# A column of ones in K's product with x, and the rounding of weights moved between stages

### Which function is being tuned?

```python
xn  = layernorm(x)
Q, K, V = split(xn @ W_in.T + b_in);  Q, K = rope(Q), rope(K)
A   = sum over tokens of (K / |K|) * V
s   = (A * Q) @ W_out.T + b_out + xn
ffn = ((silu((xn @ q8(gate_w)) * gate_s) * ((xn @ q8(up_w)) * up_s)) @ q8(down_w)) * down_s
out = x + s * silu(ffn)
```

### What does the change do?

The first two of x's halves get two columns more (`XW = D + 2`): ones beside the high half, zeros beside the low half. `gram` multiplies with the columns 1 to 512, that is without x's first feature and with the column of ones. As each row of the normalised x sums to zero, V's weights less their first column (`centre_wv`) give the same sum; V's bias stands in the last column of `wv`. `add_k`, `sum_tokens` and `take_tokens` go; `bound_a` is what is left of the last. Six blocks more are rounded in the K steps and fewer later; the sums "a", "f1", "f2" and "o" and two of the `scale_down` calls stand earlier. K's halves have three buffers in place of four.

```diff
-NKH = 4
+NKH = 3
+XW = D + 2
-ROUND_K = [0, 0, 0, 0, 0, 0, 0, 1, 1, 1, 0, 1, 1, 1, 1, 1]
+ROUND_K = [0, 0, 0, 0, 0, 0, 1, 1, 1, 1, 0, 2, 2, 2, 2, 2]
 ROUND_POST = [2, 2]
-ROUND_GU = [2, 0, 2, 2, 2, 2, 2, 0, 2, 0, 2, 0]
-ROUND_Q = [0, 2, 0, 2]
-ROUND_END = [4]
+ROUND_GU = [2, 0, 0, 2, 2, 0, 2, 0, 2, 2, 2, 0]
+ROUND_Q = [2, 0, 2, 0]
-UP_K = [0, 0, 0, 0, 0, 0, 1, 1, 1, 1, 0, 1, 1, 1, 1, 2]
-UP_POST = [2, 2, 0, 0]
-UP_GU = [1, 1, 2, 2, 2, 2, 0, 2, 0, 2, 0, 0]
-UP_Q = [1] * KC
-UP_END = [4]
+UP_K = [0, 0, 0, 0, 0, 1, 1, 1, 1, 1, 1, 1, 1, 2, 2, 2]
+UP_POST = [2, 2, 1, 1]
+UP_GU = [1, 1, 2, 0, 1, 1, 1, 1, 2, 2, 2, 0]
+UP_Q = [2, 0, 0, 0]
...
-        xn_hl = fu_flat[:, 0:NX * 2 * D].rearrange("p (n h e) -> p n h e", n=NX, h=2)
+        xn_one = fu_flat[:, 0:NX * 2 * XW].rearrange("p (n h e) -> p n h e", n=NX, h=2)
+        xn_hl = xn_one[:, :, :, 0:D]
...
-        SUMS = ["k", "q", "f0", "tokens", "a", "f1", "f2", "o"]
+        SUMS = ["k", "q", "f0", "a", "f1", "f2", "o"]
...
+            pool.memset(xn_one[:, :, 0, D:XW], 1.0).then_inc(consts_ready, 1)
+            pool.memset(xn_one[:, :, 1, D:XW], 0.0).then_inc(consts_ready, 1)
...
                         if j == 0:
                             scale_up(blocks_of(UP, NT + KC + IB + m))
-                            if m == 1:
-                                scale_down(0)
+                            if 1 <= m <= 2:
+                                scale_down(m - 1)
                 if j == 0:
-                    scale_up(blocks_of(UP, NT + KC + IB + KC))
                     for k in range(KC):
                         sum_squares("o", k)
-                    scale_down(1)
                     scale_down(2)
...
-            def add_k(t):
+            def centre_wv(m):
+                if m == 0:
...
+                    dve.tensor_scalar(wv[:, :, D], bv[:, :], 1.0, None, ALU.mult).then_inc(wv_ready, 1)
+                dve.tensor_scalar(wv[:, m, 1:D], wv[:, m, 1:D], wv[:, m, 0:1], None, ALU.subtract)\
+                    .then_inc(wv_ready, 1)
...
+            def bound_a():
                 dve.wait_ge(gram_taken, B * KC)
...
                 then(dve.tensor_reduce(a_max[:, :], asum[:, :, :], AX_X, ALU.max, apply_absolute_value=True))
                 dve.tensor_tensor(a_max2[:, :], a_max[:, :], a_max[:, :], ALU.mult).then_inc(a_max_ready, 1)
...
                     if j == 0:
-                        if i == 0:
-                            take_tokens()
+                        if i == 1:
+                            scale_a()
                         if i == 2:
-                            scale_a()
-                        if i == 3:
                             ffn_scale(1)
+                        if i == 4:
+                            add_squares("f2")
                         quantise(blocks_of(ROUND, POST + i))
-                        if i == 2:
-                            add_squares("f1")
-                        if i == 6:
-                            add_squares("f2")
...
             ffn_scale(0)
             take_gram(1)
+            bound_a()
+            add_squares("f1")
...
-                    products(ring_b[m][:, :], [(hi, xn_hl[:, t % NX, 0, :]), (hi, xn_hl[:, t % NX, 1, :]),
-                                               (lo, xn_hl[:, t % NX, 0, :])], first, end).then_inc(gram_full, 1)
+                    x_hi, x_lo = xn_one[:, t % NX, 0, 1:D + 1], xn_one[:, t % NX, 1, 1:D + 1]
+                    products(ring_b[m][:, :], [(hi, x_hi), (hi, x_lo), (lo, x_hi)], first, end).then_inc(gram_full, 1)
...
-                    if j == 0 and i == 2:
+                    if j == 0 and i == 0:
                         sum_partitions("a")
-                    if j == 0 and i == 3:
+                    if j == 0 and i == 1:
                         sum_partitions("f1")
-                    if j == 0 and i == 7:
+                    if j == 0 and i == 5:
                         sum_partitions("f2")
...
-                    if j == 0 and end == IB:
+                    if j == 0 and first == IPP:
                         sum_partitions("o")
...
-            sum_tokens()
```

More of the change, by code:

```diff
@@ L52 @@
 EARLY = 3
-ROUND_K = [0, 0, 0, 0, 0, 0, 0, 1, 1, 1, 0, 1, 1, 1, 1, 1]
+ROUND_K = [0, 0, 0, 0, 0, 0, 1, 1, 1, 1, 0, 2, 2, 2, 2, 2]
 ROUND_POST = [2, 2]
-ROUND_GU = [2, 0, 2, 2, 2, 2, 2, 0, 2, 0, 2, 0]
-ROUND_Q = [0, 2, 0, 2]
-ROUND_END = [4]
+ROUND_GU = [2, 0, 0, 2, 2, 0, 2, 0, 2, 2, 2, 0]
+ROUND_Q = [2, 0, 2, 0]
 POST = NT + len(ROUND_POST)
-ROUND = ROUND_K + ROUND_POST + ROUND_GU + ROUND_Q + ROUND_END
-UP_K = [0, 0, 0, 0, 0, 0, 1, 1, 1, 1, 0, 1, 1, 1, 1, 2]
-UP_POST = [2, 2, 0, 0]
-UP_GU = [1, 1, 2, 2, 2, 2, 0, 2, 0, 2, 0, 0]
-UP_Q = [1] * KC
-UP_END = [4]
-UP = UP_K + UP_POST + UP_GU + UP_Q + UP_END
+ROUND = ROUND_K + ROUND_POST + ROUND_GU + ROUND_Q
+UP_K = [0, 0, 0, 0, 0, 1, 1, 1, 1, 1, 1, 1, 1, 2, 2, 2]
+UP_POST = [2, 2, 1, 1]
+UP_GU = [1, 1, 2, 0, 1, 1, 1, 1, 2, 2, 2, 0]
+UP_Q = [2, 0, 0, 0]
+UP = UP_K + UP_POST + UP_GU + UP_Q
 def blocks_of(counts, step):
@@ L111, in build @@
         wo_lo = sb("wo_lo", [P, KC, D], F16)
-        wv = sb("wv", [P, KC, D])
+        wv = sb("wv", [P, KC, D + 1])
         raw = sb("raw", [P, NRAW, KC, D])
@@ L149, in build @@
         fu_flat = fu.rearrange("p h i c -> p (h i c)")
-        xn_hl = fu_flat[:, 0:NX * 2 * D].rearrange("p (n h e) -> p n h e", n=NX, h=2)
-        k_hl = fu_flat[:, NX * 2 * D:(NX + NKH) * 2 * D].rearrange("p (n h e) -> p n h e", n=NKH, h=2)
+        xn_one = fu_flat[:, 0:NX * 2 * XW].rearrange("p (n h e) -> p n h e", n=NX, h=2)
+        xn_hl = xn_one[:, :, :, 0:D]
+        k_hl = fu_flat[:, NX * 2 * XW:NX * 2 * XW + NKH * 2 * D].rearrange("p (n h e) -> p n h e", n=NKH, h=2)
         work = sb("work", [P, 4, CH])
@@ L158, in build @@
         qtmp = sb("qtmp", [P, 2, CH])
-        k_sum = sb("k_sum", [P, B, D])
         square = sb("square", [P, D], BF16)
@@ L187, in build @@
         scl = sb("scl", [P, 9])
-        a_raw = sb("a_raw", [P, B, KC])
         asum = sb("asum", [P, B, KC])
@@ L241, in build @@
         k_rotated = sem("k_rotated")
-        k_added = sem("k_added")
+        wv_ready = sem("wv_ready")
         k_hi_ready = sem("k_hi_ready")
@@ L398, in _ @@
             load_x(9)
-            sp.dma_start(wv[:, :, :], w_v.rearrange("(m p) e -> p m e", p=P)).then_inc(wv_landed, 16)
+            sp.dma_start(wv[:, :, 0:D], w_v.rearrange("(m p) e -> p m e", p=P)).then_inc(wv_landed, 16)
             for t in range(10, NT):
@@ L475, in rotate_k @@
                     if t >= 2:
-                        pool.wait_ge(k_added, t - 1)
+                        pool.wait_ge(k_lo_ready, t - 1)
                 pool.wait_ge(k_ready, t + 1)
@@ L912, in take_k, with k_low @@
                 if t >= NK:
-                    dve.wait_ge(k_added, t - NK + 1)
+                    dve.wait_ge(k_lo_ready, t - NK + 1)
                 dve.scalar_tensor_tensor(kk[:, t % NK, :], ring_a[a % NA][:, :], inv[:, SC["k"]:SC["k"] + 1],
                                          bk_row[:, :], ALU.mult, ALU.add).then_inc(k_ready, 1)
-            def add_k(t):
-                b, k = t // TPB, kk[:, t % NK, :]
+            def centre_wv(m):
+                if m == 0:
+                    dve.wait_ge(wv_landed, 16)
+                    dve.wait_ge(small_landed, 16 * 4)
+                    dve.tensor_scalar(wv[:, :, D], bv[:, :], 1.0, None, ALU.mult).then_inc(wv_ready, 1)
+                dve.tensor_scalar(wv[:, m, 1:D], wv[:, m, 1:D], wv[:, m, 0:1], None, ALU.subtract)\
+                    .then_inc(wv_ready, 1)
+            def k_low(t):
                 dve.wait_ge(k_rotated, 2 * (t + 1))
                 dve.wait_ge(krn_ready, t + 1)
[L922 to L929, removed]
                 dve.wait_ge(k_hi_ready, t + 1)
@@ L936, in take_gram @@
                 if b == 0:
-                    dve.wait_ge(wv_landed, 16)
+                    dve.wait_ge(wv_ready, KC + 1)
                 for m in range(KC):
                     dve.wait_ge(gram_full, KC * ((b + 1) * TPB - 1) + m + 1)
[L940 to L945, removed]
+                    dve.scalar_tensor_tensor(ring_b[m][:, :], ring_b[m][:, :], 1.0, wv[:, m, 1:D + 1], ALU.mult,
+                                             ALU.mult, accum_out=asum[:, b, m:m + 1]).then_inc(gram_taken, 1)
+            def bound_a():
                 dve.wait_ge(gram_taken, B * KC)
[L947 to L954, removed]
                 then(dve.tensor_reduce(a_max[:, :], asum[:, :, :], AX_X, ALU.max, apply_absolute_value=True))
@@ L1096, in _ @@
                     k_low(0)
-                    add_k(0)
             take_k(EARLY)
@@ L1101, in _ @@
             k_low(EARLY - 2)
-            add_k(EARLY - 2)
             xn_low(EARLY + LAG)
@@ L1111, in _ @@
                 k_low(t - 2)
-                add_k(t - 2)
+                if TPB - 2 <= t < TPB - 2 + KC:
+                    centre_wv(t - TPB + 2)
                 if t == 5:
@@ L1125, in _ @@
             k_low(NT - 2)
```

(5 more changed lines are left out.)

### What did one profiled run look like?

One profiled execution on the slowest core, in us unless ns is written; L12 is line 12 of the kernel. 1 busy time (PEld: TensorE's weight loads), 2 busy tenths in 40 slices (PEclk: granted clock), 3 DMA queues, 4 the chain that ended last, 5 costly groups with the idle time before them and its releaser, 6 DMA issues.

```text
span 449.3 us, 5808 instructions
## 1 busy us (share of the span) xinstructions
PE 430.4 (96%) x2082; PEld 200.1 (45%) x2090; DVE 252.2 (56%) x401; ACT 214.7 (48%) x396; POOL 181.7 (40%) x206
## 2 busy tenths in 40 slices
PE   2989999999979999899999999999999999999997
PEld 1444444444534444344444444444444444444444
DVE  5986999999678976664355101534630134354215
ACT  5677988966377648560343331034434101353410
POOL 2688888898342347344000280310008212000651
PEclk9999999999998999999999999999999999999999
DMA  7592100713304311205000000220000014000002
GB/s 282 188 345 78 48 23 1 234 42 147 95 1 147 135 52 44 67 28 186 0 1 1 1 0 1 98 88 1 1 1 0 0 28 160 1 0 1 1 0 96
DMA packets 15581, 29.50 MB, mean 66 GB/s; under 512 B 1728, under 2 KB 1984, under 8 KB 15552
## 3 DMA queue, kind: packets, MB, share of 16 engines
q1 hardware_dynamic: 15552, 29.12, 19.0%
HBM read 24.92 MB, written 4.19 MB: 65 GB/s over the span
## 4 chain that ended last, share of the span: by engine, by line
PE 63%; ACT 2%; DVE 1%; issue 1%; DVEq 0%; ACTq 0%
PE ring_b L1227 24%; PE ring_a L1227 21%; PE ring_b L1310 9%; PE ring_b L1309 8%; DVE msum L899 1%; ACT yy L604 1%; ACT wd L620 1%; ACT wo_hi L591 1%; DVE wd L903 0%; PE sums L1211 0%; DVE yy L1067 0%; DVE yy L1071 0%; DVE wu L903 0%; DVE ssqp L805 0%; DVEq L898 0%
## 5 line engine op out<-in xcount | busy, mean ns | idle before, releaser
L667 ACT ACTIVATE work<-ring_a,ngs 128x512 f32<-128x512 f32 x48 | 33.0, 687 | 114.9 <-PE ring_a L1227 114.8
L1227 PE MATMUL ring_a<-xt_hi,wg 128*128 128x512 f16 x192 | 73.7, 384 | 0.0
L1227 PE MATMUL ring_a<-xt_lo,wg 128*128 128x512 f16 x192 | 73.6, 384 | 0.0
L1310 PE MATMUL ring_b<-wd,fu 128*128 128x512 bf16 x192 | 72.8, 379 | 0.4
L1227 PE MATMUL ring_b<-xt_hi,wu 128*128 128x512 f16 x192 | 72.8, 379 | 0.0
L1227 PE MATMUL ring_b<-xt_lo,wu 128*128 128x512 f16 x192 | 72.8, 379 | 0.0
L1309 PE MATMUL ring_b<-wd,fu 128*128 128x512 bf16 x184 | 69.7, 379 | 1.5 <-ACT wd L620 1.5
L1003 DVE TENSOR_TENSOR fu<-work,fu 128x512 f16<-128x512 f32 x36 | 24.9, 693 | 63.8 <-ACT fu L673 63.8
L1038 DVE TENSOR_TENSOR raw<-ring_b,ds_row 128x512 f32<-128x512 f32 x16 | 10.9, 690 | 70.4 <-PE ring_b L1310 70.4
L1227 PE MATMUL ring_b<-fu 128*128 128x512 f16 x192 | 44.1, 379 | 0.9 <-DVE fu L931 0.9
L500 POOL TENSOR_TENSOR qtmp<-x_in,cosf 128x512 f32<-128x512 f32 x4 | 5.6, 1398 | 94.1 <-ACT x_in L646 94.1
(11 more groups left out here) (143 smaller groups left out, 769.9 us busy)
## 6 DMA issues: line engine op xcount, KB each, us to landing
x_in<-x SPq DMA_DIRECT2D x16, 256.0 KB, 2.9
raw<-x SPq DMA_DIRECT2D x16, 256.0 KB, 2.7
out<-yy SPq DMA_DIRECT2D x15, 256.0 KB, 2.1
raw<-gate_w SPq DMA_DIRECT2D x3, 1024.0 KB, 5.7
raw<-up_w SPq DMA_DIRECT2D x3, 1024.0 KB, 5.2
raw<-down_w SPq DMA_DIRECT2D x3, 1024.0 KB, 5.4
raw<-w_qk_t SPq DMA_DIRECT2D x4, 256.0 KB, 3.9
raw<-w_qk_t SPq DMA_DIRECT2D x1, 1024.0 KB, 5.2
```

Of the source, the lines that this page charges most:

```text
L667: nc.scalar.activation(silu_g[:, n % 2, :], ring_a[a % NA][:, :], ACT.Silu, scale=ngs[:, i:i + 1])\
L1227: last = pe.matmul(dst, lhs, rhs, start=start and n == 0, stop=stop and n == len(terms) - 1)
L1310: last = pe.matmul(dst[:, :], fu_lo[:, i, c:c + P], wd[:, i, :], start=False, stop=(i == IB - 1))
```

### How long did it take before?

| | |
|---|---|
| median of 3 runs | 453.59 us (451.71 to 453.99) |
| the profiled execution: its time, its span | 451.24 us, 449.3 us |
| TensorE matmul busy | 430.4 us (96% of the span) |
| VectorE busy | 252.2 us (56%) |
| ScalarE busy | 214.7 us (48%) |
| GpSimd busy | 181.7 us (40%) |

### Faster or slower?

The kernel now needs 0.68% less time.

The changed kernel takes 449.52 us (median of 7 runs, 449.03 to 449.96) where the kernel before took 453.59 us (7 runs beside it, 451.61 to 454.94). The ratio is 0.9932, with a 95% interval from 0.9914 to 0.995: 3.1 us less, between 2.3 and 3.9. The profiled execution took 449.72 us with a span of 447.9 us.

What follows compares the result with a forecast made beforehand. TensorE was taken to bound the kernel. Savings of 1.8 + 2.8 + 1.5 + 1.7 = 7.8 us, less 1.5 us of added time, gave 6.3 us: 453.6 to 447.3 us, range 443.5 to 450.8.

Steps and rivals of the forecast that it cites:

- token sums: K stage: sixteen float32 matmul records on TensorE, 1.84 us, replaced by the column of ones; all 1.8 us expected to go.
- stalls: K stage: 0.5 us allowed as added time, since ScalarE gets four more blocks there too.
- the trade on VectorE: K stage: sixteen additions leave VectorE, six roundings and the centring of V's weights come; called even.
- The waits for sums of squares and the lower clock behind them: TensorE's waits of 2.8 us, longest 2.3 us for the second feed-forward piece, plus 1.7 us of clock deficit, all expected to go.
- a new wait of 1.0 us: Second feed-forward piece's sum: TensorE stands still for one VectorE product, 0.75 us, and a short read; about 1.0 us added.
- The reason given for the end of these waits: Six blocks rounded earlier and the squares ready before the gate stage were to end the 2.8 us of waits.
- The wait before the down product: TensorE's 1.5 us wait for the first scaled block of down weights, expected to go with two blocks scaled sooner.
- The way to slower: Product with x streams from an odd 2-byte offset; at half rate it adds 44 us, near 491 us; slower given 0.06.

### Why was the prediction right in its direction and too large?

The forecast was 6.3 us less; measured were 3.1 us less (ratio 0.9932, interval 0.9914 to 0.995). Of the difference some 1.9 us lie in the K stage, forecast as 1.3 us shorter (1.8 us of token sums less 0.5 us for stalls) and measured as 0.6 us longer, 0.8 us in the gate stage and 0.4 us before the output. The measured time lies inside the stated range (443.5 to 450.8 us) although the K stage went the other way than forecast. The main cause of the outcome: the column of ones shortens the K stage by 2.3 us, while the six blocks moved into that stage, with the sums' new places, save 3.7 us behind it and cost 2.9 us in it, so that moving them yields only 0.8 us. With the column alone and every list and place of a sum as before, the K stage took 99.5 us against 101.8 before, and the gate and down stages kept their waits (its timed runs are 1.4 us faster, between 0.3 and 2.5); with the whole change the K stage took 102.4 us, the gate stage 44.2 us in place of 46.7, and the stretch from the next queries to the output 31.7 in place of 32.9.

The step that failed is the one on the K stage. The prediction called the trade on VectorE even (sixteen additions leave; six roundings and the centring of V's weights come) and set 0.5 us for stalls. The additions that left were worth only 0.6 us to TensorE beyond the token sums, and the blocks that came cost 2.9 us. The step weighed busy time against busy time, and that does not say whether TensorE waits. Over the K stage VectorE was busy 92.5 of 102 us in the kernel before, 77.1 of 103 us with the column alone and 86.3 of 103 us with the whole change: the trade on VectorE was better than even, and TensorE still lost time. What has to fit is the single step, up to the result that TensorE waits for. That is the low half of K; in VectorE's order, which it keeps, the additions stood behind it and the roundings stand ahead of it. TensorE's K step takes 5.64 us while tiles are transposed and 5.2 us after.

Where the blocks go did not matter: with one scaling moved from step 10 to step 12 the K stage stayed at 102.4 us, and with all the added work in the last three steps it was 102.6 us. In that last kernel TensorE had no such wait up to step 12, behind the first group, and then waited 2.7 us for the low half of K, with VectorE busy 19.15 of 20 us and its steps with three roundings 6.34 and 6.67 us long. That the moved work costs this time, in each of three placements, is shown.

Which engine sets the pace in each step of the changed kernel is not separated. Its steps with two roundings take VectorE up to 5.95 us (5.86 us from 77.12 to 82.98 us), but 1.0 of the 2.9 us is lost ahead of them and only 0.6 us behind the first of them. The largest single loss, 1.35 us, falls in that first one, which VectorE entered late: in the step ahead, which has no rounding, it had waited 1.69 us for ScalarE's high half of K, and ScalarE has four scalings more in the K steps. So both engines are in it. The three buffers for K in place of four are in the kernel with the column alone too, and in no profile does ScalarE's copy into them wait for TensorE's products, so they are not the cause by themselves.

The other terms, one by one:

- Token sums, 1.8 us expected: 1.7 us, right.
- The waits for sums of squares and the lower clock behind them, 2.8 + 1.7 us expected, less a new wait of 1.0 us, so 3.5 us net: 2.7 us measured. The long wait went and the clock stayed at 1.00, the 2.4 GHz level. The new wait was 1.00 us, as priced from one product of 0.75 us and a short read; with that sum one step later the gate stage fell from 44.2 to 42.9 us. What was missed are 0.4 us at the attention sum and 0.2 us at the first bank of the up product: VectorE leaves the longer K stage late, its last product with V's weights ending 3.9 us behind the first gate matmul, where it was 0.4 us before.
- The reason given for the end of these waits (six blocks rounded earlier, and the squares ready before the gate stage) was half right. The new lists of roundings do remove them: with the sums put back where they were, no wait for a sum was above 0.7 us, and the gate stage took 43.2 us in place of 44.2. The sums' earlier places add nothing. And a wait for a small sum is not a cost that can be taken out by itself: in the kernel before, with only the long-waited sum one step later, the next sum waited 6.4 us and the time rose by 1%: VectorE itself waited 1.46 us for the later sum, and its roundings, which the next reduction stands behind, came later still.
- The wait before the down product, 1.5 us expected: it went, and 0.3 us of it came back as a wait for ScalarE's query copies; 1.1 us net (32.86 to 31.72).
- The way to slower, a product that streams from an odd 2-byte offset at half rate: a group of twelve takes 2.77 us where it took 2.75, some 0.3 us over sixteen groups. Page "SBUF — State Buffer" of the Trainium skill, section "Operand start alignment", has a 16-bit operand start at any multiple of its two bytes and says that this is about legality, not speed; the trace adds that TensorE's stream is not slowed to speak of.

A part of VectorE's lateness at the end of the K stage is shown by its own rows: the same rounding instruction on a pair of blocks is listed with 1.22 us in the gate stage and with 2.28 us while GpSimd turns the queries (its multiplies 1.7 to 2.3 us each). Page "SBUF — State Buffer" of the Trainium skill, section "SBUF: two separate sides", has VectorE instructions with two SBUF inputs and GpSimd share a port pair that one holds for a whole instruction while the other is blocked; the longer rows agree. These rows stand at 113 us, behind TensorE's last wait for the low half of K at 104 us, so they bear on the small waits at the start of the gate stage. Within the K steps that instruction took 1.2 to 1.5 us. No run here took the GpSimd work away, so the share of this in the 2.9 us is open.

### What carries over to other kernels?

Moving work between two stages is worth the difference of what it costs in each, so price it in both; and in a stage of equal steps add up what the engine has to do in one step, in its order, up to the result that TensorE waits for, and compare that with TensorE's step, not the busy shares of the stage; here steps of 6.3 to 6.7 us on VectorE against 5.2 us on TensorE gave waits, and so did VectorE's own wait of 1.69 us for ScalarE. When TensorE waits for a tiny reduction, look at what stands ahead of that reduction in its engine's order and move that, not the place where the sum is read. And when two sums share a bank, leave a step between reading the first and forming the second: here that took 1.3 us off the gate stage.

### What did the runs show of the hardware?

The granted clock of one and the same program differed from run to run. Of ten executions of the kernel with the column alone, three had a mean granted clock of 1.000 and spans of 447.7 to 447.9 us, four had 0.995 or 0.996 and 448.1 to 450.2 us, and three had 0.992 and 451.2 to 451.6 us. Only one of the ten has a profile (0.996, 448.9 us); it shows one wait of 2.2 us in the gate stage with a lower clock behind it. That the others had the same wait is not shown; but a mean clock lower by 0.008 over 451 us is 3.6 us by estimate, about what lies between the fastest and the slowest of them. The kernels whose profile shows no wait above 1.1 us in the gate stage had 0.999 or 1.000 in every run; the times of the changed kernel also lie closer together (449.03 to 449.96 us) than those of the kernel before (451.61 to 454.94).

At the start TensorE runs at half rate, matmuls of the first K tile 0.43 us apart where they are 0.216 us apart later, and the step to full rate came about 15 us into the span in three profiles and about 17 us in five; the profile's granted clock reads 1.00 there, so the rows do not show a lower level for it. With the landing of the first weights this moved the start of the second K tile between 15.85 and 17.90 us. The two profiles without the column lie at 15.85 and 16.20, one with it at 16.09, the other five with it at 17.2 to 17.9; whether the change has a part in this is left open.
